# Softmax denominators of a fused graph and attention layer: summed over the key chunks by TensorE alone

## The chip, the cores and the metric

The kernel runs on one core of a Trainium2 chip. The metric is the device time of one launch in microseconds (us); a smaller time is better. A core has five engines with instruction streams of their own: TensorE (PE, matrix products, results in PSUM), VectorE (DVE), ScalarE (ACT), GpSimd (POOL) and SyncE (SP, which issues the DMAs here). Each works through its stream in order, and semaphores tie the streams together.

## The reference

For a batch of 16 graphs of 512 nodes with 128 features the reference computes a graph layer (normalise, two products, an adjacency product divided by the degree, relu, residual), and on its result a block of attention with four heads and four query sets per head (the "experts"), a gate that mixes the four, and a small feed-forward tail. The part that matters here is the causal softmax:

```python
q = jnp.einsum('bnsd,neod->bneso', sx, wq)
k = jnp.einsum('bnsd,nod->bnso', sx, wk)
v = jnp.einsum('bnsd,nod->bnso', sx, wv)
causal = jnp.where(jnp.tril(jnp.ones((s, s), bool)), 0.0, -jnp.inf)
scores = jnp.einsum('bnesd,bntd->bnest', q, k) * d ** 0.5 + causal
att = jax.nn.softmax(scores, axis=-1)
qkv = jnp.einsum('bnest,bntd->bnesd', att, v)
```

Here b = 16, n = 4 heads, e = 4 experts, s = t = 512 and d = 32, all in fp32. The softmax is a division of exp(score) by the sum of exp(score) over the keys t.

## The kernel before

One graph and one head make a block: 64 blocks in all. A block keeps its unnormalised probabilities transposed in the tile PT, keys on the 128 partitions, so the 512 keys are four chunks t = 0 to 3. Causality makes chunk t matter only for the queries from 128 t on, so its width is 512, 384, 256 or 128 queries for each of four experts; PT_OFF gives the places of the chunks. PT has two buffers, used by even and odd heads.

The kernel is a software pipeline written out by hand. The loop variable v counts graphs, k the four heads, s sixteen slots of a head; each engine's stream is the list of what stands in its slots. Head k at lag 0 has its row maxima made: PE writes scores to the MX banks (function `maxima`, lines 679 and 683; three banks in turn), DVE reduces them (`reduce_max`, L1022). At lag 1 PE transposes the maxima (tile use "mT", L731), ACT and DVE split them into mhi and mlo (L896, L1101). At lag 2 PE makes the transposed scores in eleven pieces (`scores`, L694 and L697, two ST banks), and ACT takes the exponentials into PT (`exps`, L881). At lags 2 and 3 PE multiplies them with the values (`values`, L709, tile O): for each chunk four matmuls, one for each expert, each 32 columns of the array wide and writing its own 32 partitions of PSUM.

The denominators are the tile use "L" at slot 7 of lag 3. A matmul with a 128x32 matrix of ones sums PT over the partitions, that is over the keys of one chunk. So that it need not run on every chunk, the chunks are added first: `add_chunk` (L543 to L557) makes psum = chunk 0 + chunk 1 (queries 128 to 511, 1536 elements in each partition) and then adds chunk 2 (1024 elements), both on POOL, and then chunk 3 (512 elements) on DVE. ADD_SLOT = [10, 16, 19] sets their slots, the semaphore `added` their order. In "L" PE sums queries 0 to 127 from chunk 0 (L753, four matmuls of 128 columns) and, once `added` is there, the others from psum (L757, four matmuls of 384 columns). ACT copies the result to Lsb (L907), PE transposes it ("LT", L716) and DVE takes the reciprocal rL (L1118).

All small products of a head go through two PSUM banks SH, whose users follow each other by the list USES; a user of a bank waits until its last reader has freed it. So "L" of heads 0 to 3 stands behind the readers of "xnT" and other users. "q" is read by ACT into qhi (L901) and then by DVE into qlo (L1107); "nat0" and "nat1" are the masked outputs Om (L1261) in natural order (PE L745, ACT L913 into nat).

The other lines the prediction speaks of are: xn of the second normalisation on DVE (L1040) with its rs from POOL (L617); the gate weights lw (L1152, L1154) on DVE, after which POOL mixes the experts (`mix_head`, L532, L535, L540); the exponential lex on ACT (L968), ahead of the last exponentials of a head; in the tail of the layer, txs (L1182), trs (POOL L617), fgs (L1233), nzf (L1203), h1m (L578), fmul (L582) and the output outb (L1241); the transposes of fo (PE L716), and the adjacency product (PE L784).

Of the kernel before, what the change touches and what calls it, by code (L numbers as in the profile page):

```python
# [56 lines left out]
LAST_CHUNK = [3, 7, 9, 10]  # L57

AV_SLOT = [6, 11, 16, 16]

ADD_SLOT = [10, 16, 19]


USES = [
# [194 lines left out]
def build(nc, x, adj, w_mu, w_p, w_d, w_r, out):  # L259
    ctx = ExitStack()  # L260
    with ctx:
        def sb(name, shape, dt=F32):
            return ctx.enter_context(nc.sbuf_tensor(name, shape, dt))

        def sem(name):
            return ctx.enter_context(nc.semaphore(name))
# [59 lines left out]
        mhi = sb("mhi", [J, P], F16)  # L326
        mlo = sb("mlo", [J, P], F16)
        PT = sb("PT", [P, 2, PT_W])
        psum = sb("psum", [P, NE, S - P])
        mrep = sb("mrep", [P, NH, S], BF16)  # L330
        Om = sb("Om", [P, S])
        Lsb = sb("Lsb", [P, S])
# [60 lines left out]
        mx_free = sem("max_scores_reduced")  # L393
        st_full = sem("scores_full")
        exp_done = sem("exp_done")
        added = sem("probabilities_added")
        o_done = sem("outputs_done")
        mhi_done = sem("max_high")
        v_copied = sem("v_copied")
# [140 lines left out]
            eng.tensor_tensor(mixed[:, :, n, :], half[:, n % 2, :, 0, :], half[:, n % 2, :, 1, :],  # L540
                              ALU.add).then_inc(x_pool.sem, 1)

        def add_chunk(eng, ph, v, k, b, n, t):  # L543

            i = b * 4 + n
            eng.wait_ge(exp_done, i * 11 + LAST_CHUNK[t] + 1)
            w = S - P * t
            new = PT[:, n % 2, PT_OFF[t]:PT_OFF[t] + NE * w].rearrange("p (e s) -> p e s", e=NE)
            if t == 1:
                if ph.has("L", k):  # L550
                    bank, c = use_count(ph, v, "L", k)
                    eng.wait_ge(sh_full[bank], c + 1)
                old = PT[:, n % 2, 0:NE * S].rearrange("p (e s) -> p e s", e=NE)[:, :, P:S]
            else:
                eng.wait_ge(added, i * 3 + t - 1)
                old = psum[:, :, P * (t - 1):S - P]
            eng.tensor_tensor(psum[:, :, P * (t - 1):S - P], old, new, ALU.add).then_inc(added, 1)  # L557

        def product(eng, ph, v, t, b, step):

            def row(name):
# [22 lines left out]
        @block.gpsimd  # L584
        def _(pool):

            pool.memset(mhalf[:], -0.5)
            for t in (ident, identb, maskneg):
                pool.memset(t[:], 0.0)
            pool.memset(masknegT[:], 0.0)  # L590
            pool.memset(blocks[:], 1.0)
            pool.memset(nat_w[:, :, 0:P], 0.0)
            pool.memset(fgT_s[:], 0.0)
            pool.memset(ones[:], 1.0)
            pool.memset(hS[:, :, H:H + 1], 1.0)
            pool.memset(hS[:, :, H + 1:132], 0.0).then_inc(c_done, 1)
            pool.wait_ge(c_done, 1)
            for t in (ident, identb):
                pool.affine_select(out=t[:], in_=t[:], compare_op=ALU.not_equal, fill=1.0, base=0, pattern=[[-1, P]],
                                   channel_multiplier=1)  # L600
            for n in range(NH):
                pool.affine_select(out=nat_w[:, n, 0:P], in_=nat_w[:, n, 0:P], compare_op=ALU.not_equal, fill=1.0, base=0,
                                   pattern=[[-1, P]], channel_multiplier=1)
            pool.affine_select(out=masknegT[:], in_=masknegT[:], compare_op=ALU.is_ge, fill=BIG, base=0,
                               pattern=[[0, NE], [1, P]], channel_multiplier=-1)

            pool.affine_select(out=blocks[:], in_=blocks[:], compare_op=ALU.is_ge, fill=0.0, base=0,
                               pattern=[[-D, NH]], channel_multiplier=1)
            pool.affine_select(out=maskneg[:], in_=maskneg[:], compare_op=ALU.is_ge, fill=BIG, base=0,
                               pattern=[[0, NE], [-1, P]], channel_multiplier=1).then_inc(c_done, 1)  # L610
            pool.wait_ge(c_done, 2)

            pool.affine_select(out=blocks[:], in_=blocks[:], compare_op=ALU.is_ge, fill=0.0, base=D - 1,
                               pattern=[[D, NH]], channel_multiplier=-1).then_inc(c_done, 1)

            def power(steps, dst, src):
                pool.tensor_tensor(dst, src, mhalf[:, 0:src.shape[-1]], ALU.pow).then_inc(steps.sem, 1)  # L617

            def body(ph, v):
                for k in range(4):  # L620
                    for s in range(SLOTS):
                        at = (k, s)
                        for t, slot in enumerate(ADD_SLOT[0:2]):
                            lag = 2 + slot // SLOTS
                            if slot % SLOTS == s and ph.block(k, lag):
                                add_chunk(pool, ph, v, k, *head(v, k, lag), t + 1)
                        if ph.prep and at == POOL_AT["rs"]:
                            pool.wait_ge(g_dve.sem, g_dve.after(v + 1, "var"))
                            power(g_pool, rs[:], ve[:])
                        if ph.prep and at == POOL_AT["rs2"]:  # L630
                            pool.wait_ge(g_dve.sem, g_dve.after(v + 1, "var2"))
                            power(g_pool, rs[:], ve[:])
                        for n in range(NH):
                            if ph.prev and at == POOL_AT[f"mix{n}"] and not ph.ending:
                                mix_head(pool, v - 1, n)
                        for t, b in tails(ph, v, tail_a, tail_b):
                            tail(ph, v, t, b, at)

            def tail(ph, v, t, b, at):
                if at == POOL_AT["trs"]:  # L640
                    pool.wait_ge(t.dve.sem, t.dve.after(b, "ve"))
                    power(t.pool, t.rs, t.ve)
                if at == POOL_AT["trs2"]:
                    pool.wait_ge(t.dve.sem, t.dve.after(b, "ve2"))
                    power(t.pool, t.rs, t.ve)
                for step in ("g", "fx", "h1m", "g2", "fo", "fmul"):
                    if at == POOL_AT[step] and not ph.ending:
                        product(pool, ph, v, t, b, step)

            run(pool, body)  # L650

        @block.tensor
        def _(pe):
# [4 lines left out]
            def body(ph, v):  # L658
# [66 lines left out]
                def shared_use(name, k):  # L725
# [22 lines left out]
                    elif name == "L":  # L748

                        b, n = head(v, k, 3)  # L750
                        dst, full = shared(name, k)
                        for e in range(NE):
                            nc.tensor.matmul(dst[D * e:D * e + D, 0:P], ones[:], PT[:, n % 2, e * S:e * S + P],  # L753
                                             start=True, stop=True)
                        pe.wait_ge(added, (b * 4 + n + 1) * 3)
                        for e in range(NE):
                            mm = nc.tensor.matmul(dst[D * e:D * e + D, P:S], ones[:], psum[:, e, :], start=True, stop=True)  # L757
                        mm.then_inc(full, 1)
                    elif name == "LT":
                        b, n = head(v, k, 3)  # L760
# [222 lines left out]
        def _(dve):  # L983
# [21 lines left out]
            def body(ph, v):  # L1005
# [238 lines left out]
                for k in range(4):  # L1244
                    for s in range(SLOTS):
                        at = (k, s)
                        if ph.att:
                            for pos in range(TILES):
                                if MAX_SLOT[pos] == s:
                                    reduce_max(v, k, pos)  # L1250
                        lag = 2 + ADD_SLOT[2] // SLOTS
                        if ADD_SLOT[2] % SLOTS == s and ph.block(k, lag):
                            add_chunk(dve, ph, v, k, *head(v, k, lag), C - 1)
                        if ph.block(k, 3) and s == OM_SLOT:
                            b, n = head(v, k, 3)
                            dve.wait_ge(o_done, b * 4 + n + 1)
                            dve.wait_ge(mask_in[n], (b + 1) * 16)
                            before = use_before(ph, v, "nat1", k)
                            if before:
                                dve.wait_ge(sh_full[before[0]], before[1])  # L1260
                            nc.vector.tensor_tensor(Om[:], O[:], mrep[:, n, :], ALU.mult).then_inc(om_done, 1)  # L1261
                        for name, uk, us, _ in USES:
                            if (uk, us) == at and ph.has(name, k):
                                read(name, k)
                        if ph.prep:
                            prep(v + 1, at)
                        if ph is PHASES[0] and at == VECTOR_AT["xn"]:
                            place()
                        if ph.prev:
                            mix(v - 1, at)  # L1270
                        for t, b in tails(ph, v, tail_a, tail_b):
                            tail(t, b, at)
# [38 lines left out]
```

## Time and profile before

| | us |
|---|---|
| median of three runs | 1310.55 (1305.96 to 1312.59) |
| the profiled execution, device time | 1309.88 |
| its span, first to last instruction | 1307.9 |

The mean granted TensorE clock was 0.947 of full speed. Engine busy times, as shares of the span:

| engine | busy us | share |
|---|---|---|
| PE | 1102.6 | 84% |
| DVE | 1065.4 | 81% |
| POOL | 737.3 | 56% |
| ACT | 636.8 | 49% |

From about 225 us to 1125 us the same pattern repeats once a graph, every 74 to 76 us; before it the pipeline fills, after 1200 us it drains. How to read the rows further down: in the view by line, a row has an engine, a line of the kernel, output and input tiles, shapes and count, then busy time in us and the mean duration of one in ns, then the idle time in front of it and what ended that. In the timeline a row has start, time taken, engine and line; "[0.60 <-DVE qlo L1107]" says that the engine stood idle for 0.60 us until qlo on DVE released it. A matmul in fp32 has two records, so four such matmuls show as x8.

### The profile page before, as it was taken

Reading aid. Unit: us, or ns where it says so; the run is one execution under the profiler, and the core shown is the slowest. Engines: PE = TensorE matmul, PEld = TensorE weight load, DVE = VectorE, ACT = ScalarE, POOL = GpSimd, SP = SyncE. Lnnn points to the kernel's source line nnn. Section 1 sums busy time; section 2 is a strip of 40 time slices with the busy share of each in tenths; the row PEclk is TensorE's granted clock in tenths of the full one; section 3 lists DMA queues with packets and bytes.
Section 4 is the critical chain, followed back from the end, with each engine's and each line's share of the span. In section 5 each row is a group of like instructions: output and inputs, shape, how many; then the busy total and the mean of one; then the engine's idle time right before and its main releaser. Section 6 shows DMA issues by size and latency. Waiting matters only on the chain. (4 is left out here: it accounts for less than half of the span.)

```text
span 1307.9 us, 28683 instructions
## 1 busy us (share of the span) xinstructions
PE 1102.6 (84%) x8468; PEld 621.9 (48%) x8560; DVE 1065.4 (81%) x2237; ACT 636.8 (49%) x1330; POOL 737.3 (56%) x475
## 2 busy tenths in 40 slices
PE   4799797988989888898989898898988889887723
PEld 2445363554545455454545445454545545444312
DVE  3577777988988887888988888898888889897675
ACT  1245454645555464545545554555546454554411
POOL 2033353647565574757557475856567475858421
PEclk8789898999999999999999999999999999999855
DMA  3343233232413323231423323241232222130000
GB/s 103 96 118 106 65 85 97 71 94 73 117 47 89 92 79 91 74 111 44 124 58 86 97 69 103 66 124 47 86 96 80 91 79 68 54 94 22 1 16 16
DMA packets 81892, 102.33 MB, mean 78 GB/s; under 512 B 11700, under 2 KB 61364, under 8 KB 81844
## 3 DMA queue, kind: packets, MB, share of 16 engines
q1 hardware_dynamic: 81844, 101.72, 27.5%
q8 instruction: 26, 0.43, 0.1%
q14 instruction: 22, 0.18, 0.0%
HBM read 63.41 MB, written 23.07 MB: 66 GB/s over the span
## 5 line engine op out<-in xcount | busy, mean ns | idle before, releaser
L1022 DVE TENSOR_REDUCE mx<-MX 128x1 f32<-128x384 f32 (+3 forms) x704 | 430.7, 635 | 98.8 <-PE MX L683 85.7
L881 ACT ACTIVATE PT<-ST 128x512 f32<-128x512 f32 (+1 forms) x704 | 361.5, 557 | 150.4 <-PE ST L697 146.8
L557 POOL TENSOR_TENSOR psum<-PT 128x1536 f32<-128x1536 f32 x64 | 220.2, 3440 | 160.5 <-ACT PT L881 155.3
L679 PE MATMUL MX<-KT,QT 96*128 96x512 f16 (+3 forms) x1024 | 258.6, 306 | 44.7 <-DVE mx L1022 40.6
L694 PE MATMUL ST<-QT,KT 98*128 98x512 f16 (+1 forms) x704 | 240.0, 369 | 3.5 <-ACT PT L881 1.2
L709 PE MATMUL O<-PT,V 128*32 128x512 f32 (+3 forms) x2048 | 182.5, 446 | 15.6 <-ACT PT L881 15.2
L679 PEld LDWEIGHTS MX<-KT,QT 96*128 96x128 f16 x1024 | 92.3, 99 | 213.5 <-DVE mx L1022 92.6
L683 PE MATMUL MX<-maskneg,identb 128*128 128x128 bf16 (+2 forms) x676 | 163.4, 242 | 0.0
L617 POOL TENSOR_TENSOR trs<-tve,mhalf 128x16 f32<-128x16 f32 x30 | 87.3, 2909 | 126.5 <-DVE tve L1178 124.9
L557 POOL TENSOR_TENSOR psum<-psum,PT 128x1024 f32<-128x1024 f32 x64 | 150.7, 2355 | 2.1 <-ACT PT L881 1.2
L697 PE MATMUL ST<-masknegT,identb 128*128 128x128 bf16 (+1 forms) x640 | 149.4, 233 | 0.0
L617 POOL TENSOR_TENSOR rs<-ve,mhalf 128x4 f32<-128x4 f32 x32 | 32.5, 1016 | 167.8 <-DVE ve L1035 166.6
L745 PE MATMUL SH<-nat_w,Om 128*128 128x144 f32 x512 | 97.5, 315 | 23.2 <-DVE mlo L1101 13.0
L913 ACT COPY nat<-SH 128x288 f32<-128x288 f32 x128 | 51.0, 398 | 122.2 <-PE SH L745 73.5
L745 PEld LDWEIGHTS SH<-nat_w,Om 128*128 128x128 f32 x512 | 73.3, 198 | 71.3 <-DVE mlo L1101 18.7
L694 PEld LDWEIGHTS ST<-QT,KT 98*128 98x128 f16 x704 | 70.4, 100 | 72.1 <-ACT PT L881 23.1
L709 PEld LDWEIGHTS O<-PT,V 128*32 128x32 f32 x2048 | 45.6, 109 | 83.6 <-issue 36.7
L697 PEld LDWEIGHTS ST<-masknegT,identb 128*128 128x128 bf16 x704 | 70.5, 100 | 18.2 <-issue 9.9
L683 PEld LDWEIGHTS MX<-maskneg,identb 128*128 128x128 bf16 x704 | 69.7, 99 | 10.9 <-issue 0.9
L737 PE MATMUL SH<-sxT,wq_s 128*128 128x512 f32 x128 | 72.0, 645 | 2.3 <-DVE klo L1111 1.5
L532 POOL TENSOR_TENSOR prod<-nat,lw 128x512 f32<-128x512 f32 x60 | 63.0, 1051 | 16.0 <-DVE lw L1154 16.0
L784 PE MATMUL SH<-hS,adj_f 128*128 128x130 f32 x512 | 63.4, 278 | 8.3 <-DVE qlo L1107 7.8
(179 smaller groups left out, 1758.0 us busy)
## 6 DMA issues: line engine op xcount, KB each, us to landing
QT<-q_scratch SPq DMA_DIRECT2D x128, 256.0 KB, 3.9
adj_i<-adj SPq DMA_DIRECT2D x16, 1024.0 KB, 6.9
q_scratch<-qhi SPq DMA_DIRECT2D x64, 128.0 KB
q_scratch<-qlo SPq DMA_DIRECT2D x64, 128.0 KB
mrep<-nonzero_scratch SPq DMA_DIRECT2D x64, 128.0 KB
xin<-x SPq DMA_DIRECT2D x16, 256.0 KB, 2.9
x2ring<-x SPq DMA_DIRECT2D x16, 256.0 KB, 2.5
KT<-khi SPq DMA_DIRECT2D x128, 32.0 KB, 3.1
```

Source lines behind the costliest of these rows:

```text
L557: eng.tensor_tensor(psum[:, :, P * (t - 1):S - P], old, new, ALU.add).then_inc(added, 1)
L617: pool.tensor_tensor(dst, src, mhalf[:, 0:src.shape[-1]], ALU.pow).then_inc(steps.sem, 1)
L679: nc.tensor.matmul(MX[:, mx_bank(n, pos), i * w:i * w + w], QT[0:96, n, e0 + i, P * c:P * c + P], KT[0:96, n, 0:w], start=(i == 0), stop=F ...
L683: nc.tensor.matmul(diag, identb[:], maskneg[:, 0:ne, :], start=False, stop=True).then_inc(mx_full, 1)
L694: nc.tensor.matmul(bank, KT[:, n, P * t:P * t + P], QT[0:98, n, e0:e0 + ne, P * t:S], start=True, stop=False)
L697: nc.tensor.matmul(bank[:, :, 0:P], identb[:], masknegT[:, 0:ne, :], start=False, stop=True).then_inc(st_full, 1)
L709: mm = nc.tensor.matmul(O[D * e:D * e + D, P * t:S], V[:, n, t, :], PT[:, n % 2, a:a + w], start=(t == 0), stop=(t == C - 1))
L737: nc.tensor.matmul(dst, wq_s[:, n, :], sxT[:], start=True, stop=True).then_inc(full, 1)
L745: mm = nc.tensor.matmul(dst[:, i * NATW:i * NATW + NATW], Om[:, c * P:c * P + P], nat_w[:, n, :], start=True, stop=True)
L784: mm = nc.tensor.matmul(dst[:, i * 130:i * 130 + 130], adj_f[:, ic, jc * P:jc * P + P], hS[:, ic, 0:130], start=(ic == 0), stop=(ic == C - 1))
L881: nc.scalar.activation(PT[:, n % 2, a:a + ne * w], ST[:, (11 * n + c) % 2, 0:ne * w], ACT.Exp, scale=SCALE).then_inc(exp_done, 1)
L1022: nc.vector.tensor_reduce(mx[:, n % 2, e0:e0 + ne, c], tile, AX.X, ALU.max).then_inc(mx_free, 1)
```

## The change

The three additions of a block are removed: `add_chunk`, its calls in the streams of POOL and DVE, its slots, its semaphore and its tile psum. In "L", PE runs the matmul with ones on each of the four chunks and lets PSUM accumulate: 16 matmuls instead of 8, and no wait on `added`.

```diff
-ADD_SLOT = [10, 16, 19]
...
-        def add_chunk(eng, ph, v, k, b, n, t):
-
-            i = b * 4 + n
-            eng.wait_ge(exp_done, i * 11 + LAST_CHUNK[t] + 1)
...
-            eng.tensor_tensor(psum[:, :, P * (t - 1):S - P], old, new, ALU.add).then_inc(added, 1)
...
-                        for t, slot in enumerate(ADD_SLOT[0:2]):
-                            lag = 2 + slot // SLOTS
-                            if slot % SLOTS == s and ph.block(k, lag):
-                                add_chunk(pool, ph, v, k, *head(v, k, lag), t + 1)
...
-                        for e in range(NE):
-                            nc.tensor.matmul(dst[D * e:D * e + D, 0:P], ones[:], PT[:, n % 2, e * S:e * S + P],
-                                             start=True, stop=True)
-                        pe.wait_ge(added, (b * 4 + n + 1) * 3)
-                        for e in range(NE):
-                            mm = nc.tensor.matmul(dst[D * e:D * e + D, P:S], ones[:], psum[:, e, :], start=True, stop=True)
+                        for t in range(C):
+                            w = S - P * t
+                            for e in range(NE):
+                                a = PT_OFF[t] + e * w
+                                mm = nc.tensor.matmul(dst[D * e:D * e + D, P * t:S], ones[:], PT[:, n % 2, a:a + w],
+                                                      start=(t == 0), stop=(t == C - 1))
                         mm.then_inc(full, 1)
...
-                        lag = 2 + ADD_SLOT[2] // SLOTS
-                        if ADD_SLOT[2] % SLOTS == s and ph.block(k, lag):
-                            add_chunk(dve, ph, v, k, *head(v, k, lag), C - 1)
```

## Rows read from the trace of the kernel before

**Rows 1.** The page, part 1: busy us (share of the span) xinstructions.
```profile
PE 1102.6 (84%) x8468; PEld 621.9 (48%) x8560; DVE 1065.4 (81%) x2237; ACT 636.8 (49%) x1330; POOL 737.3 (56%) x475
```

**Rows 2.** By stretch of 75 us: PE, PEld, DVE, ACT, POOL busy, clock, DMA.
```profile
600.00:675.00 75.00, 66.91 (x522) 37.90 (x523) 63.60 (x137) 39.53 (x83) 47.73 (x30) 0.98 0.30 84
```

**Rows 3.** Groups by line: the additions, and the matmuls on their sum.
```profile
L557 POOL TENSOR_TENSOR psum<-PT 128x1536 f32<-128x1536 f32 x64 | 220.2, 3440 | 160.5 <-ACT PT L881 155.3 <-PE SH L716 5.1
...
L557 POOL TENSOR_TENSOR psum<-psum,PT 128x1024 f32<-128x1024 f32 x64 | 150.7, 2355 | 2.1 <-ACT PT L881 1.2
...
L757 PE MATMUL SH<-psum,ones 128*32 128x384 f32 x512 | 53.7, 492 | 4.2 <-DVE psum L557 4.2
...
L557 DVE TENSOR_TENSOR psum<-psum,PT 128x512 f32<-128x512 f32 x64 | 48.9, 765 | 2.6 <-POOL psum L557 2.6
```

**Rows 4.** Timeline, 606 to 611 us, PE: values on chunk 0, denominators.
```profile
606.33 1.06 PE L709 MATMUL O<-PT,V 128*32 128x512 f32 x8
...
609.53 0.43 PE L753 MATMUL SH<-PT,ones 128*32 128x128 f32 x8 [0.60 <-DVE qlo L1107]
...
609.77 0.83 PE L757 MATMUL SH<-psum,ones 128*32 128x384 f32 x8
```

**Rows 5.** Groups by line and form on DVE: the same operation at two places.
```profile
L1040 DVE TENSOR_SCALAR xn<-x,mv,rs 128x128 f32<-128x128 f32 x64 | 56.7, 945 | 1.1 <-POOL rs L617 1.1
...
L1040 DVE TENSOR_SCALAR xn<-xin,mv,rs 128x128 f32<-128x128 f32 x64 | 17.7, 336 | 1.9 <-POOL rs L617 1.9
```

**Rows 6.** Timeline, 576 to 581 us: an addition, xn, and the PE behind.
```profile
576.04 3.43 POOL L557 TENSOR_TENSOR psum<-PT 128x1536 f32<-128x1536 f32 x1
...
576.73 3.60 DVE L1040 TENSOR_SCALAR xn<-x,mv,rs 128x128 f32<-128x128 f32 x4
...
580.98 0.34 PE L679 MATMUL MX<-KT,QT 96*128 96x384 f16 x1 [1.29 <-DVE mx L1022]
```

**Rows 7.** Timeline, 603 to 609 us: an addition, lw, and what follows.
```profile
603.80 2.35 POOL L557 TENSOR_TENSOR psum<-psum,PT 128x1024 f32<-128x1024 f32 x1
...
604.59 1.65 DVE L1152 TENSOR_TENSOR lw<-lex,lrec 128x64 f32<-128x64 f32 x1
...
607.76 0.40 ACT L913 COPY nat<-SH 128x288 f32<-128x288 f32 x1 [3.52 <-POOL prod L532]
...
608.30 0.63 PE L716 MATMUL SH<-ident,fo 128*128 128x128 f32 x4 [0.43 <-ACT nat L913]
```

**Rows 8.** Timeline of one graph: other PE waits, and two stretched DVE operations.
```profile
590.79 0.43 PE L753 MATMUL SH<-PT,ones 128*32 128x128 f32 x8 [0.91 <-DVE mlo L1101]
...
593.00 0.76 PE L745 MATMUL SH<-nat_w,Om 128*128 128x144 f32 x4 [0.81 <-DVE qlo L1107]
...
601.38 0.42 PE L709 MATMUL O<-PT,V 128*32 128x128 f32 x8 [0.88 <-ACT PT L881]
...
616.56 1.09 DVE L1233 TENSOR_TENSOR fgs<-fex,frec 128x16 f32<-128x16 f32 x1
...
618.53 0.34 PE L679 MATMUL MX<-KT,QT 96*128 96x384 f16 x1 [0.73 <-DVE mx L1022]
...
622.32 0.76 PE L745 MATMUL SH<-nat_w,Om 128*128 128x144 f32 x4 [0.99 <-DVE mlo L1101]
...
638.18 1.68 DVE L1182 TENSOR_TENSOR txs<-txc,trs 128x512 f32<-128x512 f32 x1
...
640.82 2.05 PE L784 MATMUL SH<-hS,adj_f 128*128 128x130 f32 x16 [0.67 <-DVE qlo L1107]
```

**Rows 9.** Timeline of DVE while the pipeline drains.
```profile
1220.51 2.85 DVE L1182 TENSOR_TENSOR txs<-txc,trs 128x512 f32<-128x512 f32 x1 [1.94 <-POOL trs L617]
1223.49 0.69 DVE L567 TENSOR_TENSOR ty<-txs,wr_s 128x512 f32<-128x512 f32 x1
...
1228.36 3.30 DVE L1203 TENSOR_SCALAR nzf<-fxT 128x512 f32<-128x512 f32 x1 [0.22 <-ACT fxT L938]
1231.79 2.61 DVE L578 TENSOR_TENSOR h1m<-h1r,nzf 128x512 f32<-128x512 f32 x1
```

More of the change, by code:

```diff
@@ L328, in build @@
         PT = sb("PT", [P, 2, PT_W])
-        psum = sb("psum", [P, NE, S - P])
         mrep = sb("mrep", [P, NH, S], BF16)
@@ L395, in build @@
         exp_done = sem("exp_done")
-        added = sem("probabilities_added")
         o_done = sem("outputs_done")
@@ L541, in mix_head @@
                               ALU.add).then_inc(x_pool.sem, 1)
-        def add_chunk(eng, ph, v, k, b, n, t):
-            i = b * 4 + n
-            eng.wait_ge(exp_done, i * 11 + LAST_CHUNK[t] + 1)
[L547 to L556, printed above, removed]
-            eng.tensor_tensor(psum[:, :, P * (t - 1):S - P], old, new, ALU.add).then_inc(added, 1)
         def product(eng, ph, v, t, b, step):
```

## The prediction, made before the changed kernel was run

> **What bounds the kernel now.** I read the page's busy shares first, then the view by stretches, then PE's idle times in the timeline of one graph, each followed to what ended it. PE is busy for 84% of the span and DVE for 81% [rows 1], so neither alone is the bound. In the middle of the run PE works 66.9 of 75 us and DVE 63.6, with the clock at 0.98, so practically at its upper level [rows 2]. PE's missing 8.1 us are what the timeline must explain. A graph shows ten waits of PE of over 0.15 us: 1.29 [rows 6], 0.43 [rows 7], 0.60 [rows 4], six in [rows 8] (0.91, 0.81, 0.88, 0.73, 0.99, 0.67), and one of 0.18 for xn that I only name. Together 7.5 us; all but two of them (0.88 and 0.43, on ACT) end with DVE. So the end is set by PE's stream plus the places where DVE comes late. What DVE does late costs time; what it merely does, beside PE, does not.
>
> Why is DVE late? The same xn operation takes 336 ns where it reads xin and 945 ns where it reads x [rows 5]. The second one stands beside POOL's addition: four xn, 1.34 us at 336 ns each, took 3.60 us while the addition ran from 576.04 to 579.47 us, and PE then waited 1.29 us for a maximum [rows 6]. The gate weights lw, only 64 elements in a partition, took 1.65 us and began to run freely only when the addition of 603.80 ended at 606.15 [rows 7]; fgs, 16 elements, took 1.09 us; txs took 1.68 us [rows 8] where a similar operation of 512 elements takes 0.69 us [rows 9]. POOL's additions are off every PE wait in the direct sense (PE waited 4.2 us in all for the sum) [rows 3], but they hold back DVE.
>
> **The change part by part.** *Added on PE.* The sum over partitions now streams 512 + 384 + 256 + 128 = 1280 columns for each expert, where it was 128 + 384 = 512. The four experts sit in different columns of the array and run side by side: the matmul group over 512 columns takes 1.06 us in the values product, and the present denominators, also 512 columns, run from 609.53 to 610.60 us, 1.07 us [rows 4]. The part over 128 columns takes 0.43 and that over 384 takes 0.83 [rows 4], so 256 more columns cost 0.40 to 0.43 us, say 1.67 ns a column, and the rest of each group (0.2 us) is a start-up that a following group hides. Thus 768 more columns are 1.28 us, L takes 2.35 us, and 64 blocks make 64 x 1.28 = **82 us** more work on PE. If every chunk exposed its start-up again it would be 64 x (1.28 + 3 x 0.2 - 0.2) = 108 us; I take 82, as the two groups of today already overlap.
> The Trainium skill, "TensorE: Matmul & The Clock Gate", section "Measured speedup vs the span model", gives 3.07x for four tiles of the array in place of 4x. By that, an estimate, the added work would be 1.28 x 4 / 3.07 = 1.67 us a block and 25 us more in all; the rows of the values product show the group at the full-overlap time, so I stay with them.
>
> *Removed on POOL.* Two additions of 3.44 and 2.36 us a block, 371 us in all [rows 3]. Nobody waits for POOL long, so directly this is worth nothing. Indirectly it takes away DVE's stretching.
>
> *Removed on DVE.* 64 additions, 48.9 us, 0.765 us each [rows 3], and the stretching. For a graph the stretched operations that I follow give back 3.60 - 1.34 = 2.3 (xn), about 1.4 (lw, 1.65 less some 0.2 for a 64-element operation), 0.9 (fgs), 1.0 (txs): 5.6 us, plus 3.1 for four additions, so DVE falls from 63.6 to about 55 us a graph.
>
> *What PE gets back, wait by wait.* 1.29: xn ends 2.3 us sooner, gone. 0.91 before L (bank waits for mlo, behind an addition on DVE): 0.68 to 0.77 of it go, I take 0.7. 0.81 after that L (bank waits for qlo, which does not depend on L): L itself is now 1.28 us longer, so it covers this wait, gone. 0.88 (values wait for the last exponential, which stands behind lex, which waits for the gate's DVE chain): whether that chain is stretched has no row here, so the bounds are nothing and all 0.88, and I take 0.5, the middle and a little, since lw of the same chain is the most stretched operation of all. 0.43 and 0.60: both hang on lw. lw late makes POOL's prod late, ACT's copy of nat waits 3.52 us for prod, and qhi and qlo stand behind it; without the addition that chain is over 1.4 us sooner, both gone. 0.73: fgs is 0.9 sooner, gone. 0.67: txs is 1.0 sooner, gone. 0.18: gone. 0.99 (mlo behind outb): outb waits for POOL's fmul and meets POOL's prod, neither removed; it stays. Sum 1.29 + 0.7 + 0.81 + 0.5 + 1.03 + 0.73 + 0.67 + 0.18 = 5.9 us a graph. Each wait that goes also lets the next matmul start inside the one before; the first matmul after it takes 0.34 us where 0.17 to 0.22 suffice to follow, so some 0.15 each, 8 x 0.15 = 1.2. Together 7.1 us.
>
> *Against it.* PE will then run within 2% of the period, and waits that PE's own lateness hides today can appear. The trace cannot show them. Bounds: none, or up to all 5.9 again. I take one of the size of the one that stays, 1.0 us a graph, since DVE has then over 18 us of free time a graph and the dense runs of DVE lie ahead of only two or three of PE's waits.
>
> *The drain.* Here PE is not dense and DVE's chain is the path: txs 2.85, nzf 3.30 and h1m 2.61 against 0.69 each [rows 9] are 2.2 + 2.6 + 1.9 = 6.7 us that lie beside POOL's additions, and three of DVE's own additions (2.1) lie on the same chain: 9 us back.
>
> *The sum*, on the profiled execution's 1309.9 us: +82 (L), + 14 (new waits, 14 graphs with the full pattern), - 14 x 7.1 = -99, - 9 (drain) = **-12 us, 1298 us**; the median of the runs (1310.55) stands 0.7 us higher, which I neglect.
>
> *Queues.* Nothing is moved past a DMA. The wait on `added` goes; L now waits for what it waited for already: its bank. PT's last reader is now L's own matmul, but ACT copies L to Lsb before it starts the block that overwrites that buffer, so no new wait arises. ACT's copy to Lsb comes 1.28 us later, and the exponentials behind it in its stream too; PE's own scores for them come equally later.
>
> **Rivals.**
> *The waits stay (slower).* The waits on qlo and mlo are chains PE, ACT, DVE, PE through a bank of SH; if their length comes from latency and not from DVE's load, a shorter queue on DVE doesn't shorten them, and PE pays for L in full. It decides at 82 + 0 - 9 = 73 us, or 5.2 us a graph: below that recovered, the change loses. For it: PE is already at 89% in the middle and L is on PE. Against: [rows 6, 7] show two waits whose cause is the stretching. With half of the 7.1 us recovered and the drain: 82 - 50 - 9 = +23, **1333 us**; with none, 1383.
> *The stretching moves.* POOL still runs prod, half, trs and fmul, earlier than before, and lw, fgs, txs and outb may meet these. Per meeting DVE loses at most one POOL operation, 1.05 (prod) to 2.9 us (trs), as much as now. If half of the waits tied to it (1.29, 0.43, 0.60, 0.73, 0.67 = 3.7) remain: 14 x 1.9 = +26 against the forecast, **1324 us**.
> The Trainium skill, "SBUF — State Buffer", section "Who interferes with whom", says that VectorE and GpSimd share one pair of ports, that whichever issues first holds it for the whole instruction and that the other blocks fully. The stretched operations agree (lw ends just after the addition does); by this rule every POOL operation left is such a block, which is what this rival prices.
> *Everything clears (faster still).* No new waits, and the one of 0.99 and the rest of the 0.88 go with them: 14 x (1.0 + 1.4) = -34, **1264 us**.
> *It does not do what it says.* If PE were to run the chunks' groups one after another without overlap, 108 in place of 82: **1324 us**; the trace of L will show it.
>
> **How the numbers follow.** Forecast (1280 to 1303.9 us) 0.40; everything clears, or most of it, 0.15; a tie around 1310 within 0.5%, the bound of what a measurement of this kernel can tell from no change (1304 to 1317), 0.17; the stretching moves or overlap fails 0.10; the waits stay 0.18. So faster 0.55, same 0.17, slower 0.28. Cases of both signs share the chance; the forecast's own range is 1280 to 1312. The range for 8 in 10 goes down to 1268, leaving only the last of the clearing case, and up to 1345, past the half-recovered case but short of the full 1383.
>
> **What the profile after would show.** L: sixteen matmuls from start to end in about 2.35 us. xn from x at about 336 ns, lw near 0.2 us, fgs near 0.2, txs near 0.7. DVE's busy time down by over 120 us, POOL's by 371. PE's idle time in a stretch of 75 us from 8.1 to about 3 us. If PE is 95% busy or more and the time is the same, L ate the gain; if PE's waits for DVE remain at 5 us a graph while xn and lw are short, the first rival is right.

## The result, and the profile after

| | before | after |
|---|---|---|
| median, us | 1310.59 | 1263.51 |
| runs, us | 1305.96 to 1312.59 | 1262.0 to 1265.07 |
| span of the profiled execution | 1307.9 | 1263.0 |

The ratio is 0.9646 with a 95% interval of 0.9618 to 0.9674: 47 us faster, where 12 were forecast (1298 us, range 1268 to 1345). The direction was right, the size was a quarter of what came, and the time lies below the range.

The page of the changed kernel, part 1, against [rows 1]:

```profile
PE 1155.1 (91%) x9584; PEld 647.3 (51%) x9584; DVE 914.7 (72%) x2173; ACT 635.7 (50%) x1330; POOL 364.2 (29%) x347
```

The view by stretches, with the columns of [rows 2]:

```profile
600.00:675.00 75.00, 73.11 (x620) 41.73 (x621) 58.15 (x146) 41.36 (x88) 25.40 (x23) 1.00 0.31 91
```

PE works 73.1 of 75 us instead of 66.9: its idle time fell from 8.1 to 1.9 us. VectorE lost 151 us of busy time, of which its own additions are only 49.

The groups by line and form on VectorE, against [rows 5, 7, 8]; the means (ns) are what to look at:

```profile
L1158 DVE TENSOR_TENSOR txs<-txc,trs 128x512 f32<-128x512 f32 x30 | 20.4, 678 | 4.3 <-POOL trs L597 4.3
L1217 DVE TENSOR_TENSOR outb<-x2ring,fmul 128x512 f32<-128x512 f32 x15 | 18.0, 1203 | 0.5
...
L1016 DVE TENSOR_SCALAR xn<-x,mv,rs 128x128 f32<-128x128 f32 x64 | 16.8, 325 | 1.1 <-POOL rs L597 1.1
...
L1128 DVE TENSOR_TENSOR lw<-lex,lrec 128x64 f32<-128x64 f32 x16 | 3.6, 225 | 0.6
...
L1209 DVE TENSOR_TENSOR fgs<-fex,frec 128x16 f32<-128x16 f32 x15 | 2.6, 175 | 0.5
```

xn went from 945 to 325 ns, lw, fgs and txs to their unstretched times, and outb stayed at 1203. One more operation of the kernel before was stretched, in the gate's chain on VectorE ahead of lex: zr, which began at 598.22 us while GpSimd's addition ran from 595.48 to 598.92. Timelines, before and after:

```profile
598.22 1.09 DVE L1140 TENSOR_TENSOR zr<-nat,rL 128x256 f32<-128x256 f32 x1
...
577.42 0.59 DVE L1116 TENSOR_TENSOR zr<-nat,rL 128x256 f32<-128x256 f32 x1
```

Its 0.50 us match the 0.51 that PE's wait of 0.88 lost; the prediction had no row for them.

The timeline of one graph, with the three waits of PE over 0.15 us that are left (there were ten):

```profile
569.53 2.36 PE L732 MATMUL SH<-PT,ones 128*32 128x512 f32 x32 [0.30 <-DVE mlo L1077]
...
580.07 0.43 PE L685 MATMUL O<-PT,V 128*32 128x128 f32 x8 [0.37 <-ACT PT L857]
...
600.06 0.76 PE L721 MATMUL SH<-nat_w,Om 128*128 128x144 f32 x4 [0.89 <-DVE mlo L1077]
```

The first row is the new L: sixteen matmuls in 2.36 us, as worked out. The prediction's side estimate of 1.67 us for the added columns would have made it 2.74 us, and it isn't. The forecast had said which waits would stay: 0.2 of the 0.91 (0.30 measured), 0.38 of the 0.88 (0.37), and all of the 0.99 (0.89). The extra wait of 1.0 us that it added on top does not exist.

The drain, timeline of VectorE, against [rows 9]:

```profile
1180.70 0.68 DVE L1158 TENSOR_TENSOR txs<-txc,trs 128x512 f32<-128x512 f32 x1
1181.52 0.69 DVE L547 TENSOR_TENSOR ty<-txs,wr_s 128x512 f32<-128x512 f32 x1
1189.03 0.43 DVE L1179 TENSOR_SCALAR nzf<-fxT 128x512 f32<-128x512 f32 x1 [0.21 <-ACT fxT L914]
1191.86 0.69 DVE L558 TENSOR_TENSOR h1m<-h1r,nzf 128x512 f32<-128x512 f32 x1 [2.40 <-ACT h1r L916]
```

2.85, 3.30 and 2.61 us became 0.68, 0.43 and 0.69. From the first exponentials of the last graph to the end it took 139.1 us before (1168.8 to 1307.9) and 131.0 after (1132.0 to 1263.0).

Something that the prediction did not look at is the clock. By stretches of 20 us, the same columns, the kernel before:

```profile
130.00:150.00 20.00, 15.49 (x110) 7.60 (x109) 13.80 (x21) 8.29 (x17) 5.66 (x3) 0.91 0.30 83
205.00:225.00 20.00, 17.65 (x115) 8.79 (x117) 12.40 (x21) 8.44 (x18) 4.68 (x2) 0.83 0.16 40
```

and the changed kernel at the same times:

```profile
130.00:150.00 20.00, 19.56 (x169) 9.76 (x162) 11.79 (x24) 10.68 (x22) 0.70 (x1) 1.00 0.42 118
205.00:225.00 20.00, 19.12 (x152) 9.53 (x150) 12.77 (x28) 11.14 (x25) 0.55 (x1) 1.00 0.27 71
```

Between 75 and 1135 us TensorE fell to its lower level, 1.2 GHz, eight times before and never after. What a fall costs can be read from graphs with and without one, both in the kernel before:

```profile
354.40:428.80 74.40, 66.25 (x528) 37.27 (x534) 64.60 (x138) 39.58 (x85) 47.73 (x30) 1.00 0.30 86
428.80:504.30 75.50, 67.89 (x528) 38.33 (x534) 64.05 (x138) 39.54 (x85) 47.75 (x30) 0.98 0.28 82
```

The stretches are one graph each, from first exponentials to first exponentials: 1.1 to 1.2 us longer with a fall. The kernel before, run 33 times beside the experiments, shows the same from one execution to the next: 1304.8 us at a mean clock of 0.951, 1315.4 at 0.941, and over all 33 a mean clock lower by 0.001 goes with 0.8 us more. After, a graph takes 72.2 us from 272 to 1068 us (the two before it take 68 to 69):

```profile
416.50:488.70 72.20, 70.36 (x599) 39.59 (x598) 55.55 (x134) 39.50 (x84) 24.36 (x23) 1.00 0.31 88
```

### The profile page after: what moved, and what is told of

Its sections match the earlier page's. It is cut to its first block, busy times and chain, and to the rows that moved or that the text cites. A ratio compares the mean times of both kernels' runs of the same rounds, so it can differ in the third digit from the quotient of the medians.

```text
span 1263.0 us, 30275 instructions
## 1 busy us (share of the span) xinstructions
PE 1155.1 (91%) x9584; PEld 647.3 (51%) x9584; DVE 914.7 (72%) x2173; ACT 635.7 (50%) x1330; POOL 364.2 (29%) x347
## 4 chain that ended last, share of the span: by engine, by line
PE 72%; DVE 14%; issue 5%; ACT 2%; DVEq 1%; POOL 1%; POOLq 0%; ACTq 0%
PE SH L732 12%; PE O L685 10%; PE MX L655 9%; PE ST L670 8%; PE SH L721 6%; PE SH L692 4%; PE SH L760 4%; PE MX L659 3%; PE ST L673 3%; PE SH L713 3%; PE SH L749 2%; DVE mx L998 2%; DVE outb L1217 1%; PE SH L814 1%; PE SH L803 1%
## 5 line engine op out<-in xcount | busy, mean ns | idle before, releaser
L998 DVE TENSOR_REDUCE mx<-MX 128x1 f32<-128x384 f32 (+3 forms) x704 | 435.1, 637 | 152.0 <-PE MX L659 140.2
L655 PE MATMUL MX<-KT,QT 96*128 96x512 f16 (+3 forms) x1024 | 255.8, 303 | 5.7 <-DVE mx L998 5.2
L670 PE MATMUL ST<-QT,KT 98*128 98x512 f16 (+1 forms) x704 | 236.1, 363 | 3.3 <-ACT PT L857 1.8
L659 PE MATMUL MX<-maskneg,identb 128*128 128x128 bf16 (+2 forms) x704 | 172.8, 245 | 0.0
L673 PE MATMUL ST<-masknegT,identb 128*128 128x128 bf16 (+2 forms) x704 | 172.0, 244 | 0.0
L732 PE MATMUL SH<-PT,ones 128*32 128x512 f32 (+3 forms) x2048 | 152.7, 439 | 6.2 <-DVE mlo L1077 5.3
L732 PEld LDWEIGHTS SH<-PT,ones 128*32 128x32 f32 x2048 | 60.4, 110 | 95.1 <-issue 73.6
L721 PE MATMUL SH<-nat_w,Om 128*128 128x144 f32 x512 | 92.5, 303 | 12.5 <-DVE mlo L1077 11.7
L721 PEld LDWEIGHTS SH<-nat_w,Om 128*128 128x128 f32 x512 | 70.0, 190 | 56.3 <-DVE mlo L1077 17.7
L883 ACT COPY Lsb<-SH 128x512 f32<-128x512 f32 x64 | 37.5, 586 | 119.3 <-PE SH L732 119.3
L673 PEld LDWEIGHTS ST<-masknegT,identb 128*128 128x128 bf16 x704 | 69.6, 99 | 17.8 <-issue 9.9
L659 PEld LDWEIGHTS MX<-maskneg,identb 128*128 128x128 bf16 x704 | 69.2, 98 | 10.9 <-issue 0.9
```

The lines of the kernel that those rows point to most:

```text
L655: nc.tensor.matmul(MX[:, mx_bank(n, pos), i * w:i * w + w], QT[0:96, n, e0 + i, P * c:P * c + P], KT[0:96, n, 0:w], start=(i == 0), stop=F ...
L659: nc.tensor.matmul(diag, identb[:], maskneg[:, 0:ne, :], start=False, stop=True).then_inc(mx_full, 1)
L670: nc.tensor.matmul(bank, KT[:, n, P * t:P * t + P], QT[0:98, n, e0:e0 + ne, P * t:S], start=True, stop=False)
L673: nc.tensor.matmul(bank[:, :, 0:P], identb[:], masknegT[:, 0:ne, :], start=False, stop=True).then_inc(st_full, 1)
L721: mm = nc.tensor.matmul(dst[:, i * NATW:i * NATW + NATW], Om[:, c * P:c * P + P], nat_w[:, n, :], start=True, stop=True)
L732: mm = nc.tensor.matmul(dst[D * e:D * e + D, P * t:S], ones[:], PT[:, n % 2, a:a + w], start=(t == 0), stop=(t == C - 1))
```

## The experiments

All were timed beside the kernel before. The theory: GpSimd's additions hold up VectorE operations beside them, PE waits for these, and once that is gone PE alone is the bound, with L on its path. The main rival: what counted was VectorE's load, or the chain of three additions that L waited for. A second rival, which no run was made for, is that the additions also hold up what stands behind them in GpSimd's own stream; the run with memsets bears on it.

**Stand-ins for GpSimd's additions.** To the changed kernel:

```diff
+            part = psum[:, :, P * (t - 1):S - P]
+            eng.tensor_tensor(part, part, part, ALU.add).then_inc(added, 1)
```

> The changed kernel (1263.5 us) with GpSimd's two additions put back as stand-ins: same slots, same waits on the exponentials, same sizes (1536 and 1024 elements in a partition, two SBUF inputs), but on a tile of their own that nobody reads. The outputs are those of the reference. Theory 1 (GpSimd's additions hold up VectorE operations beside them, and TensorE waits for those): xn from x back from 325 to about 940 ns, lw, fgs and txs over 1 us again, TensorE's waits of 1.29, 0.43, 0.60, 0.73, 0.67 and 0.18 us a graph back, 3.9 us and start-ups, less what the longer L covers: 1310 to 1335 us. Theory 2 (it was VectorE's own addition, or the chain of three additions that L had to wait for): 1260 to 1268 us, whatever GpSimd does beside.

Measured: 1292.8 us, 29 above the changed kernel. Outside what the second theory allows, and below what the first expected. The groups of GpSimd show one reason: the stand-ins were not faithful.

```profile
L553 POOL TENSOR_TENSOR psum<-psum 128x1536 f32<-128x1536 f32 x64 | 177.9, 2780 | 198.0 <-ACT PT L885 198.0
```

Adding a tile to itself took 2.78 us where adding two chunks of PT had taken 3.44 [rows 3]. The size of this run says little; its sign stands.

**Memsets in their place.**

```diff
+            part = psum[:, 0:3328 if t == 1 else 2256]
+            eng.sem_inc(passed, 1)
+            eng.memset(part, 0.0).then_inc(added, 1)
```

> As the run before, but GpSimd's stand-ins are memsets of about the same duration (3328 and 2256 elements in a partition), which write SBUF and read nothing. If what blocks VectorE is a read interface that the two engines share, the operations with two SBUF inputs (lw, fgs, txs, outb) stay short, and only xn (one input, written to SBUF) can be stretched by a shared write side: 1263 to 1290 us. If any work on GpSimd does it, the time is that of the run with additions, 1310 to 1335 us.

Measured: 1291.4 us, 1 us above the upper end, and as slow as the run before. But other operations were hit. The groups of VectorE by form:

```profile
L1097 DVE TENSOR_SCALAR nzT<-sxT 128x512 bf16<-128x512 f32 x16 | 50.9, 3179 | 0.0
L1044 DVE TENSOR_SCALAR xn<-x,mv,rs 128x128 f32<-128x128 f32 x64 | 49.4, 1391 | 1.1 <-POOL rs L621 1.1
...
L1156 DVE TENSOR_TENSOR lw<-lex,lrec 128x64 f32<-128x64 f32 x16 | 3.6, 225 | 0.6
```

lw, with two inputs in SBUF, ran freely beside a memset, and was at 1033 ns beside the stand-in additions. xn and nzT, with one input, were stretched to 1391 and 3179 ns. In the timeline nzT lies across a whole memset, and PE waits 0.63 us behind it:

```profile
605.08 3.45 DVE L1097 TENSOR_SCALAR nzT<-sxT 128x512 bf16<-128x512 f32 x1
605.38 2.87 POOL L554 MEMSET psum<- 128x3328 f32 x1
...
609.52 0.66 PE L720 MATMUL SH<-ident,Lsb 128*128 128x128 f32 x4 [0.63 <-DVEq L1232]
```

That lw met the memset and was not slowed is seen in the timeline, and also what GpSimd itself did next:

```profile
596.34 1.98 POOL L554 MEMSET psum<- 128x2256 f32 x1
597.14 0.22 DVE L1156 TENSOR_TENSOR lw<-lex,lrec 128x64 f32<-128x64 f32 x1
598.27 1.05 POOL L533 TENSOR_TENSOR prod<-nat,lw 128x512 f32<-128x512 f32 x1
599.36 0.40 ACT L917 COPY nat<-SH 128x288 f32<-128x288 f32 x1 [2.57 <-POOL prod L533]
```

prod needs lw, and lw was done long before, yet prod began only when the memset ended: it stands behind it in GpSimd's stream. In the kernel before the addition ended at 606.15 and prod began at 606.68, 0.53 us later, for which it waited for lw. So a free lw alone would have brought prod forward by some 0.5 us (an estimate from these rows), and the rest of the 1.4 us by which ScalarE's wait for prod fell in the changed kernel (from 3.52 to 2.10) came from GpSimd's own stream being free. PE's waits of 0.43 and 0.60 hang on this chain; how they divide between the two was not measured.

So two ways of blocking exist. The Trainium skill, "SBUF — State Buffer", section "Who interferes with whom", says the same: an instruction with two SBUF inputs meets only a GpSimd instruction that reads, and the tensor_scalar forms that use both ports meet any. These rows agree on both halves. They don't show that the earlier start decides, which the prediction quoted from there: nzT's row starts 0.30 us before the memset's, while GpSimd's mixed was still running, and ends 0.28 us after it.

**VectorE's addition alone put back.**

```diff
+            eng.tensor_tensor(pv[:], pv[:], pv[:], ALU.add).then_inc(added_v, 1)
```

> The changed kernel with only VectorE's addition put back as a stand-in (512 elements in a partition, slot 3 of lag 3, after the last exponential), on a tile of its own that nobody reads. Outputs are those of the reference. Theory 1: 64 x 0.68 = 44 us of VectorE work lies mostly in its free time; the wait of TensorE in front of L of head 2 grows from 0.30 to about 1.0 us a graph, and the drain by 2 us: 1270 to 1280 us. Theory 2 (VectorE's load is the bound): 1290 us or more.

Measured: 1277.1 us, 13.6 above the changed kernel, as the first theory had it. The wait in front of L, timeline:

```profile
573.43 2.36 PE L756 MATMUL SH<-PT,ones 128*32 128x512 f32 x32 [0.91 <-DVE mlo L1103]
```

0.30 became 0.91, the very wait of the kernel before [rows 8]. Of a graph's four additions, in all 50 us in the run, the one in front of mlo of head 2 shows in this wait, one of 0.17 for xn is back too, and a graph is 1.0 us longer.

**L cut short.** The denominators are left wrong: the sums are of a tile of ones.

```diff
-                        for t in range(C):
...
+                        for e in range(NE):
+                            mm = nc.tensor.matmul(dst[D * e:D * e + D, 0:S], ones[:], flat[:], start=True, stop=True)
```

> The changed kernel with L cut to one group of four matmuls over 512 columns, of a tile of ones: the denominators are left wrong, 768 columns of TensorE work a block (64 x 1.28 = 82 us) are left out. If TensorE is the bound of the changed kernel, nearly all of it comes back, less waits that L had covered (0.8 us a graph): 1190 to 1215 us. If handshakes with VectorE set the pace, less than half comes back: 1225 us or more.

Measured: 1193.7 us. 69.8 of the 82 us come back, 85%, so PE is the bound of the changed kernel. A graph takes 67.9 us, 4.3 less instead of 5.12, and the timeline has the missing 0.8:

```profile
540.27 0.76 PE L723 MATMUL SH<-nat_w,Om 128*128 128x144 f32 x4 [0.82 <-DVE qlo L1081]
```

That is the wait of 0.81 that the prediction said the longer L would cover.

**All stand-ins, with the long and with the short L.**

> The changed kernel with the stand-ins of both engines, GpSimd's two and VectorE's one: the loads of the kernel before, but L on TensorE at its new length and waiting for none of them. Outputs are those of the reference. If the costs add up as the single runs had them (29 us and 14 us over 1263.5), 1300 to 1312 us, the same as the kernel before: then 82 us more work on TensorE cost nothing while the waits were there. If TensorE pays for its longer L wherever it stands, the time is 82 us above the kernel before less the 4 us that it waited for the sum, about 1380 us. The second theory on the clock: TensorE's clock fell eight times between 75 and 1200 us in the kernel before and never in the changed one; with the long L covering part of the waits it should hardly fall here.

> The run with both engines' stand-ins, and L cut to four matmuls over 512 columns of a tile of ones (denominators left wrong, additions not waited for). So it has all loads of the kernel before, L at the old length, and only the wait for the sum is gone. If that wait was worth nothing beyond TensorE's 4 us: 1295 to 1310 us, and the clock dips again as before. If the chain of three additions ahead of L held the kernel up, it comes out near 1240 us (1307 less 70, what the short L gave in the changed kernel).

Measured: 1308.75 us with the long L, 1258.05 with the short one. The first looks like a proof that the loads explain the kernel before (ratio 0.9989, 0.9974 to 1.0003) and is a coincidence: the second differs from the kernel before, by the theory, only in a wait of 4 us, and is 52 us faster, a time that lies in neither of its expected ranges. The loads of the two could then not be those of the kernel before; the next three runs have the real additions. The clock, as expected, did not fall with the long L between 75 and 1140 us; with the short one it fell six times.

**The real additions, with the long L.** add_chunk stands again in both streams, with its semaphore, and nobody reads the sum. One wait differs from the kernel before: the first addition of a block no longer waits for L of the block before. That PT isn't overwritten too soon is seen to by

```diff
+                        wait(act, added, (b * 4 + n - 1) * 3)
```

> The stand-ins of the earlier runs took 2.75 and 1.89 us where GpSimd's real additions took 3.44 and 2.36, so they were too short. Here the three real additions stand again, of the same tiles at the same slots, but L sums the four chunks itself and waits for none; ScalarE waits for the additions of two heads before, which are long done. Outputs are those of the reference. So this is the kernel before with nothing but the longer L. The shorter stand-ins gave 51 us for the longer L when all loads were there: 1340 to 1360 us if the same holds here; 1305 to 1315 us if the longer L hides in TensorE's waits.

Measured: 1353.0 us, ratio 1.0329 (1.0286 to 1.0371) to the kernel before. Within the expectation: the longer L does cost, 42 us. A graph takes 77.2 us against 74.3 without a clock fall, 2.9 more and not 5.12. The difference of 2.2 is the sum of four waits that are shorter here: 0.81 is covered, 0.73 [rows 8] is gone, 1.29 is 0.74 and 0.99 is 0.88. The 0.73 is gone although GpSimd adds as before:

```profile
711.64 3.44 POOL L555 TENSOR_TENSOR psum<-PT 128x1536 f32<-128x1536 f32 x1
...
715.22 0.17 DVE L1232 TENSOR_TENSOR fgs<-fex,frec 128x16 f32<-128x16 f32 x1
...
755.07 0.34 PE L677 MATMUL MX<-KT,QT 96*128 96x384 f16 x1 [0.74 <-DVE mx L1021]
```

The addition ends at 715.08, just ahead of fgs; before, fgs fell into it (614.19 to 617.63 against 616.56). A shift of the streams by a microsecond moved that meeting away.

**The real additions, with the short L** (denominators left wrong, as above).

> The three real additions, and L as four matmuls over 512 columns of a tile of ones, waiting for nothing (denominators left wrong). So this is the kernel before without its wait for the sum. If that wait was worth only the 4 us that the trace put down to it: 1300 to 1310 us, with the clock dips still there. If the chain of additions ahead of L held more: 1258 to 1285 us.

Measured: 1306.1 us, ratio 0.9976 (0.9951 to 1.0001): the wait for the sum was worth at most 4.7 us, and no difference is also possible. The chain of additions, as something that L waits for, did not hold the kernel up.

**GpSimd's two real additions alone.**

> The changed kernel with GpSimd's two real additions put back, unread. Outputs are those of the reference. With the shorter stand-ins it was 1292.8 us. If the stretching of VectorE's operations is what costs, lw, fgs, txs and xn come back to 1.6, 0.9, 1.2 and 0.9 us, TensorE's waits of 1.29, 0.60 and 0.73 us a graph with them, and the time is 1310 to 1335 us; with no more than the stand-ins' cost, 1290 to 1296 us.

Measured: 1335.3 us, 71.8 above the changed kernel, at the upper end of the first expectation. Means were xn 996, lw 1404, txs 1218, but fgs 219 ns. A graph takes 76.1 us, 3.9 more. Most of the waits are back, one of them at half its size: 0.74 (of 1.29), 0.88, 0.43, 0.49 (of 0.60) and 0.65 (of 0.67). The 0.73 behind fgs is not, as fgs did not meet an addition. The 0.88 shows how much the length of an addition decides: zr took 1.10 us here, its last part inside the addition, and 0.59 beside the shorter stand-ins, where the wait was 0.38. Timeline:

```profile
664.20 3.44 POOL L555 TENSOR_TENSOR psum<-PT 128x1536 f32<-128x1536 f32 x1 [1.30 <-ACT PT L880]
664.68 3.82 DVE L1039 TENSOR_SCALAR xn<-x,mv,rs 128x128 f32<-128x128 f32 x4
...
669.15 0.34 PE L677 MATMUL MX<-KT,QT 96*128 96x384 f16 x1 [0.74 <-DVE mx L1021]
...
689.40 0.43 PE L707 MATMUL O<-PT,V 128*32 128x128 f32 x8 [0.88 <-ACT PT L880]
...
692.62 1.65 DVE L1151 TENSOR_TENSOR lw<-lex,lrec 128x64 f32<-128x64 f32 x1
...
696.33 0.63 PE L714 MATMUL SH<-ident,fo 128*128 128x128 f32 x4 [0.43 <-ACT nat L912]
...
697.45 2.36 PE L754 MATMUL SH<-PT,ones 128*32 128x512 f32 x32 [0.49 <-DVE qlo L1106]
...
730.00 2.05 PE L782 MATMUL SH<-hS,adj_f 128*128 128x130 f32 x16 [0.65 <-DVE qlo L1106]
```

With the others this makes a table of medians in us:

| | long L | short L |
|---|---|---|
| real additions (three) | 1353.0 | 1306.1 (the kernel before, which waits for the sum: 1310.6) |
| GpSimd's two only | 1335.3 | |
| none | 1263.5 (the changed kernel) | 1193.7 |

The longer L costs 47 us beside the additions and 70 without them. The additions cost 112 beside the short L and 89.5 beside the long one, 71.8 of these GpSimd's and 17.8 VectorE's.

**Two ways to go on.** VectorE has time again and PE has none, so the last chunk can go back:

```diff
+            old = PT[:, n % 2, PT_OFF[2]:PT_OFF[2] + NE * 2 * P].rearrange("p (e s) -> p e s", e=NE)[:, :, P:2 * P]
+            new = PT[:, n % 2, PT_OFF[3]:PT_OFF[3] + NE * P].rearrange("p (e s) -> p e s", e=NE)
+            eng.tensor_tensor(psum[:], old, new, ALU.add).then_inc(added, 1)
```

> A candidate: VectorE adds chunk 3 to the second half of chunk 2 (512 elements in a partition, at slot 5, behind the read of the maxima), and L sums chunk 0, chunk 1, the first half of chunk 2 and that sum: 128 columns less on TensorE, 64 x 0.21 = 14 us. Outputs are those of the reference. If TensorE is the bound and the addition lies in VectorE's free time: 1250 to 1257 us. If the addition puts one of TensorE's waits on qlo or mlo back by its 0.68 us a graph or more, 1260 to 1272 us.

Measured: 1260.0 us, 3.5 below the changed kernel, at the lower end of the second expectation. The ratio to the kernel before is 0.9615 (0.9595 to 0.9636), which overlaps that of the changed kernel, so the gain is not shown. In a graph PE waits once for the sum inside L, a wait that is new:

```profile
563.29 1.93 PE L747 MATMUL SH<-PT,ones 128*32 128x512 f32 x24 [0.30 <-DVE mlo L1096]
...
565.51 0.42 PE L751 MATMUL SH<-psum,ones 128*32 128x128 f32 x8 [0.28 <-DVE psum L552]
```

The other one moves GpSimd's work away from outb:

```diff
-    "rs": (0, 0), "rs2": (1, 8), "mix0": (3, 3), "mix1": (3, 4), "mix2": (3, 5), "mix3": (3, 15), "trs": (0, 12),
+    "rs": (0, 0), "rs2": (1, 8), "mix0": (3, 3), "mix1": (3, 4), "mix2": (3, 5), "mix3": (3, 6), "trs": (0, 12),
```

> The changed kernel with GpSimd's mixing of head 3 moved from slot 15 to slot 6 of head 3, so that its product no longer runs beside outb on VectorE. Outputs are those of the reference. outb was 1203 ns against 691 alone, and TensorE waits 0.89 us a graph for the mlo behind it. If sharing an interface with GpSimd is what stretches outb: outb near 690 ns, that wait 0.4 us, and 0.5 us x 14 graphs: 1255 to 1260 us. If not, 1263 us.

Measured: 1256.1 us, as expected (ratio 0.9580, 0.9560 to 0.9600). outb is unstretched, and the wait behind it fell from 0.89 to 0.37:

```profile
593.38 0.69 DVE L1217 TENSOR_TENSOR outb<-x2ring,fmul 128x512 f32<-128x512 f32 x1
...
596.06 0.76 PE L721 MATMUL SH<-nat_w,Om 128*128 128x144 f32 x4 [0.37 <-DVE mlo L1077]
```

> Both candidates together: chunk 3 added to the second half of chunk 2 on VectorE at slot 5 (1260.0 us alone, 3.5 below the changed kernel) and GpSimd's mixing of head 3 at slot 6 (1256.1 us alone, 7.4 below). They act on different waits, so 1251 to 1255 us; if the shorter L uncovers the wait that the second takes away, 1256 us or more. Outputs are those of the reference.

Measured: 1251.6 us, ratio 0.9555 (0.9516 to 0.9593) to the kernel before; 11.9 us below the changed kernel, where 3.5 and 7.4 make 10.9.

## Why the prediction was wrong, point by point

**What bounded the kernel before: right.** PE's stream and the places where VectorE came late. Putting back GpSimd's two real additions, whose sum nobody reads, costs 71.8 us, and five of the waits come back with them, in whole or in part. Incomplete in one place: that GpSimd's additions cost directly nothing leaves out prod, which stood behind them in GpSimd's own stream as much as it waited for lw.

**L's own length: right as a duration** (2.36 us against 2.35). That not all of it would show, as a wait of 0.81 lies behind it, was right too: that wait is back at 0.82 with the short L.

**The waits recovered: right.** 5.9 us and start-ups 1.2 against L's 5.12 make -2.0 us a graph. Measured, between graphs without a clock fall, 74.3 against 72.2: -2.1. Waits of over 0.15 us fell from 7.5 to 1.6, by 5.9, and PE's busy time rose by 4.1 where 5.12 less 1.2 were forecast. Of the three waits left, the sizes were forecast within 0.1 us. For the 0.88 that was in part luck: the 0.5 was the middle of its bounds, and it is zr's stretching that makes it so.

**"Against it": the step that failed.** The prediction added 1.0 us a graph, 14 us in all, for waits that might newly appear, its size borrowed from the one wait that it expected to stay. None appeared. VectorE's share fell to 72% of the span, and no wait of PE over 0.15 us in the graph read is a new one. The allowance was put in the middle instead of in the range.

**The clock: a second step that failed, priced at nothing.** The rows read were of stretches at 0.98 and 1.00, and the prediction took the clock as a constant. Beside the waits that cost PE 8 us a graph its clock also fell, eight times, one of them twice as long as the others; nine times 1.2 us is some 11 us. In the run with short L and real additions (as many waits as before) it fell twelve times between 75 and 1140 us, with the real additions and the long L four times, with the real additions of GpSimd alone twice, in the changed kernel never. So the falls go with the waits. That a fall costs time with the kernel unchanged is seen in the 33 executions above; what makes the clock fall in one graph and not in the next, no run shows.

**The edges: under-sized by about 5 us.** The prediction had +10 for eight blocks outside the 14 full graphs and -9 for the drain. Measured: the fill and first graph 4.6 longer (first exponentials of the second graph at 135.3 instead of 130.7), the drain 8.1 shorter, L's blocks in it included. In the drain PE is not dense and the longer L cost nothing that shows: with the real additions it took 138.8 us with the long L and 139.1 before.

The three, 14 + 11 + 5, are 30 of the 33 us between -12 and the span's -44.9; the steady 0.1 a graph is another 1.4.

**The rivals.** That the waits stay is refuted, and so is that the matmuls of L don't overlap. That the stretching moves to GpSimd's other work is not seen: outb is stretched, as it was before, and xn, lw, fgs and txs are not. The clearing case gave 1264 us, and 1263.5 was measured, yet not for its reason: it let the waits of 0.99 and 0.88 vanish, and 0.89 and 0.37 of them are there. What it had right is that no new wait came; the clock did the rest, so the match is luck.

**The range** ended at 1268 and missed by 4.5 us. The working's own sum without the allowance was 1284, and what the clock gave back, some 11 us, stood in no case, so the low end had no room for it.

## What to carry to other kernels

Work on GpSimd whose result nobody waits for can still be dear, here 72 us: look for one VectorE operation with two mean durations, follow what waits behind the long one, and look also at what stands behind that work in GpSimd's own stream. The sum made wait by wait came out within 0.1 us a graph here; a lump added against unknown waits belongs in the range, not in the forecast, and a stretch where TensorE waits and its clock falls must be priced as a term of its own. A stand-in is only as good as its duration: compare it with the row of what it stands for before its time is read.

## What the runs showed of the hardware

- On GpSimd, adding a tile to itself in place took 2780 ns for 1536 elements in a partition, adding two chunks of PT into another tile 3440 ns; whether it is the same addresses or the strides of PT was not separated. A memset of 3328 elements took 2.87 us.
- A GpSimd memset did not stretch a VectorE operation with two SBUF inputs (lw 225 ns, within the memset), and stretched tensor_scalar with one (nzT 3179 ns on average, against 537 in the changed kernel; xn 1391 against 325). An addition on GpSimd stretched both (lw 1404, xn 996 ns).
- The same 82 us of TensorE work cost 47 us beside VectorE's and GpSimd's additions and 70 without them.
- A fall of TensorE's clock to its lower level made a graph of 74.4 us 1.1 to 1.2 us longer.
